# A decoder layer on one core: five of eight down-weight jobs quantised inside self-attention instead of in the opening stage

**Trace summary.** How to read it: one execution, slowest core, us unless ns; L and a number is a source line. 1 busy time by engine, 2 the same in 40 slices (tenths; PEclk the granted TensorE clock), 3 DMA queues, 4 the chain that set the end, 5 groups by cost and what they waited for, 6 DMA issues and landing times.

```text
span 1265.5 us, 25848 instructions
## 1 busy us (share of the span) xinstructions
PE 996.2 (79%) x7366; PEld 749.1 (59%) x7367; DVE 977.0 (77%) x2276; ACT 744.9 (59%) x1882; POOL 621.7 (49%) x813
## 2 busy tenths in 40 slices
PE   0334966861699899896899999983799999999990
PEld 0323433431477777773566667652688888888880
DVE  6894799999888888874688888856576777777773
ACT  4785634432288888882455655540466666666663
POOL 3897587777244444442255555544234334333333
PEclk9755978876788999987899999996899999999995
DMA  4953200000323333322122222230112122122124
GB/s 177 402 196 139 96 1 13 20 33 17 124 90 125 136 119 112 112 77 75 34 93 99 95 95 95 92 121 17 31 39 41 33 39 36 36 41 35 37 31 141
DMA packets 56028, 105.83 MB, mean 84 GB/s; under 512 B 10080, under 2 KB 41824, under 8 KB 55472
## 3 DMA queue, kind: packets, MB, share of 16 engines
q1 hardware_dynamic: 47872, 92.52, 20.9%
q0 software_dynamic: 8112, 12.78, 5.6%
HBM read 70.96 MB, written 34.32 MB: 83 GB/s over the span
## 4 chain that ended last, share of the span: by engine, by line
PE 50%; DVE 24%; issue 7%; POOL 4%; ACT 3%; DMA 2%; DVEq 0%; ACTq 0%; POOLq 0%; SPq 0%
PE banks L2014 15%; PE banks L2024 10%; DVE mix_sums L679 4%; PE banks L1380 4%; PE banks L1423 3%; PE banks L1402 3%; DVE whole_stat L232 2%; DVE whole_stat L233 2%; PE banks L1415 2%; DVE peak L1159 2%; PE banks L1372 2%; DVE carry L669 2%; DVE probs L1162 2%; DVE carry L666 2%; PE banks L913 1%
## 5 line engine op out<-in xcount | busy, mean ns | idle before, releaser
L2097 DVE SCALAR_TENSOR_TENSOR expert_gate<-banks,expert_steps,expert_chunk 128x128 f32<-128x128 f32 x546 | 166.1, 346 | 96.9 <-ACT expert_chunk L2059 95.0
L2014 PE MATMUL banks<-expert_parts,levels 128*128 128x128 bf16 x3276 | 228.9, 220 | 8.3 <-issue 5.5
L2014 PEld LDWEIGHTS banks<-expert_parts,levels 128*128 x3276 | 202.7, 98 | 49.1 <-issue 21.4
L2024 PE MATMUL banks<-down,up 128*128 x546 | 176.2, 406 | 0.0
L2059 ACT COPY expert_chunk<-banks 128x256 f32<-128x256 f32 x273 | 101.5, 372 | 103.4 <-PE banks L2014 103.4
L2154 POOL DMA_INDIRECT summed_d<-expert_y,expert_target x39 | 62.4, 1601 | 180.3 <-ACT expert_y L2069 170.8
L527 PE MATMUL banks<-x_turned,w_rkv 128*128 128x512 f32 (+1 forms) x192 | 100.8, 685 | 39.4 <-DVE weight L660 38.8
L2063 ACT ACTIVATE silu<-expert_gate,expert_steps 128x128 f32<-128x128 f32 x273 | 110.7, 406 | 16.2 <-DVE expert_gate L2097 16.0
L422 PE MATMUL banks<-consts,level 128*128 128x128 f32 x154 | 35.6, 424 | 87.1 <-POOL level L405 87.1
L1128 POOL TENSOR_TENSOR whole<-whole_level,whole_stat 128x896 bf16<-128x896 f32 x32 | 53.2, 1685 | 102.3 <-DVE whole_level L1199 102.3
L2104 DVE SCALAR_TENSOR_TENSOR up<-expert_gate,expert_steps,silu 128x128 f32<-128x128 f32 x273 | 94.0, 344 | 9.3 <-ACT silu L2063 9.3
(11 more groups left out here) (237 smaller groups left out, 2535.7 us busy)
## 6 DMA issues: line engine op xcount, KB each, us to landing
whole_raw<-in_weight_jobs SPq DMA_DIRECT2D x16, 896.0 KB, 4.9
raw<-in_weight_jobs SPq DMA_DIRECT2D x11, 896.0 KB, 5.5
numbers_d<-turned SPq DMA_DIRECT2D x11, 896.0 KB, 5.0
levels_d<-whole_t SPq DMA_DIRECT2D x16, 448.0 KB, 2.7
levels<-levels_d SPq DMA_DIRECT2D x16, 448.0 KB, 3.4
down<-numbers_d SPq DMA_DIRECT2D x16, 448.0 KB, 4.2
normed_d<-normed_parts SPq DMA_DIRECT2D x16, 192.0 KB, 1.9
attend_w<-numbers_d SPq DMA_DIRECT2D x3, 896.0 KB, 6.7
```

What stands on the lines that cost most here:

```text
L2014: last = pe.matmul(banks[:, at, (m * DC + c) * ROWS:(m * DC + c + 1) * ROWS], levels[:, bass.ds(expert * (2 * JOB) + (m * JOB + (f * DC + ...
L2024: last = pe.matmul(banks[:, Y + j, 0:D], up[j][:, f, :], down[:, bass.ds(expert * JOB + f * D, D)], start=(f == 0), stop=(f == FC - 1))
L2097: last = dve.scalar_tensor_tensor(out=gate[slot(j, f)][:, m, :], in0=halves(at)[:, m, 1, :], scalar=steps[j][:, m, 1, f:f + 1], in1=chunk[ ...
```

**Timings so far.**

| what | value |
|---|---|
| median time of 3 runs | 1266.79 us (1266.73 to 1269.02) |
| profiled execution, its own time | 1267.29 us |
| its span | 1265.5 us |
| PE busy in the span | 996.2 us (79%) |
| DVE busy | 977.0 us (77%) |
| ACT busy | 744.9 us (59%) |
| POOL busy | 621.7 us (49%) |
| DMA | 105.83 MB moved, 84 GB/s in the mean |

**Computes.**

```python
def qgroup(w):                       # 4-bit groups of 128 along the input dimension
    w2 = w.reshape(-1, 128)
    wmax, wmin = w2.max(-1, keepdims=True), w2.min(-1, keepdims=True)
    scales = clip(wmax - wmin, 1e-05, None) / 15
    base = clip(round(-wmin / scales), 0, 15)
    return ((clip(round(w2 / scales) + base, 0, 15) - base) * scales).reshape(w.shape)

x = layernorm(x + rwkv_mix(x))                  # forward and backward scan over 4 x 512 tokens
x = layernorm(x + cross_attention(x, ctx))
xn = rms(x, g1)                                 # 16 rows of 128 tokens, 256 wide
q, k, v = (xn @ qgroup(w).T for w in (w_q, w_k, w_v))
k, v = qgroup(k) before rope, qgroup(v)         # 8 query heads, 2 key heads of 128
h = x + causal_attention(rope(q), rope(k), v) @ qgroup(w_o).T
hn = rms(h, g2)
p = top 2 of softmax(hn @ w_gate.T), made to sum to 1
moe = sum over 8 experts of p_e * ((silu(hn @ qgroup(w1[e]).T) * (hn @ qgroup(w3[e]).T)) @ qgroup(w2[e]).T)
x = layernorm(h + moe)
```

**Modification.** Preparation makes six jobs: self-attention's three and the down weights of three experts. It clips a whole job in one DVE instruction between two constants, since the rounding's bias now holds each group's base, and POOL turns levels into numbers with two whole-job instructions (subtract the bias, multiply by the scale) instead of fourteen. The steps come from `group_range` and `group_bias`, which cross-attention uses already. The inputs of mixing are loaded in halves between the jobs, and cross-attention's weights are loaded in mixing. The other five jobs are made in self-attention, in place in the buffer `down`, each spread over several steps: range on DVE (half a job a step, steps 0 to 9), steps and clip on DVE (odd steps), rounding on ACT (half a job a step, steps 2 to 11), two instructions on POOL (steps 4 to 13), and transposes on PE with copies on ACT (seven tiles a step, steps 6 to 15). The loops of both stages are written out.

```diff
+LATE = 5
+PREPARED = NUMBERS - LATE
...
+    def load_mix_half(self, sp, src, dst, c):
+        sp.dma_start(dst[:, c, :], src[c * P:(c + 1) * P, :]).then_inc(self.mix_loads, 16)
+    def load_mix_small(self, sp):
         t = self.t
-        for src, dst in ((t["rkv_t"], self.w_rkv), (t["x_fwd_t"], self.x_turned[0]), (t["x_bwd_t"], self.x_turned[1]),
-                         (t["out_t"], self.w_out)):
-            sp.dma_start(dst[:, :, :], src.rearrange("(c p) n -> p c n", p=P)).then_inc(self.mix_loads, 16)
+        sp.dma_start(self.w_out[:, :, :], t["out_t"].rearrange("(c p) n -> p c n", p=P)).then_inc(self.mix_loads, 16)
         sp.dma_start(self.decay[:, :], t["decay"]).then_inc(self.mix_loads, 16)
         sp.dma_start(self.first[:, :], t["first"]).then_inc(self.mix_loads, 16)
         self.load_group(sp, 0)
...
-def group_steps(dve, st, a, groups):
...
-    TURNS = NUMBERS // 3 - 1
-    DVE_TILES = 10
-    def in_pipeline(emit, eng, st=None, per=None):
-        with eng.Fori(0, TURNS) as i:
...
+    k.dequantised = dequantised = k.semaphore("dequantised")
+    def in_pipeline(emit):
+        for n in range(PREPARED):
+            emit(n % 3, n, n // 3, PREPARED - 1 - n)
...
-        for n in range(2):
-            element(n, n, begin=True)
-        k.load_mix_inputs(sp)
-        k.load_cross_weights(sp)
-        with sp.Fori(0, TURNS) as i:
-            for d in range(3):
-                element((2 + d) % 3, 3 * i + 2 + d)
-        for n in range(3 * TURNS + 2, NUMBERS):
-            element(n % 3, n, more=False)
-        for n in range(NUMBERS - 2, NUMBERS):
+        for n in range(PREPARED):
+            if n + 3 < PREPARED:
+                sp.wait_ge(rounded, n + 1)
+                load(n % 3, n + 3)
+            if n == 0:
+                k.load_mix_half(sp, t["rkv_t"], k.w_rkv, 0)
+            if n == 1:
+                k.load_mix_half(sp, t["rkv_t"], k.w_rkv, 1)
+            if n == 2:
+                k.load_mix_half(sp, t["x_fwd_t"], k.x_turned[0], 0)
+                k.load_mix_half(sp, t["x_fwd_t"], k.x_turned[0], 1)
+                k.load_mix_small(sp)
+            if n == 3:
+                k.load_mix_half(sp, t["x_bwd_t"], k.x_turned[1], 0)
+                k.load_mix_half(sp, t["x_bwd_t"], k.x_turned[1], 1)
+            if n >= 2:
+                store((n - 2) % 3, n - 2)
...
-            group_steps(dve, st, stat[j], raw[j][:, :, :]).then_inc(scale_ready, 1)
+            group_range(dve, st, stat[j], raw[j][:, :, :])
+            group_bias(dve, st, stat[j], spaced).then_inc(scale_ready, 1)
         def element(j, n, i, more):
             if more:
                 steps_of((j + 1) % 3, n + 1, i + (j + 1) // 3)
             dve.wait_ge(rounded, n + 1)
-            for a in range(DVE_TILES):
-                last = dve.tensor_scalar(level[j][:, a, :], level[j][:, a, :], stat[j][:, LOW, a:a + 1],
-                                         stat[j][:, HIGH, a:a + 1], ALU.max, ALU.min)
-            last.then_inc(clipped, 1)
+            dve.tensor_scalar(level[j][:, :, :], level[j][:, :, :], MAGIC, MAGIC + LEVELS, ALU.max,
+                              ALU.min).then_inc(clipped, 1)
         dve.tensor_copy(k.ident16[:, :], k.ident).then_inc(k.s_fill, 1)
+        for j in range(3):
+            st.did(dve.memset(stat[j][:, SHIFT, :], MAGIC))
         steps_of(0, 0, 0)
-        st.done(1, 8)
-        in_pipeline(element, dve, st, 24)
+        in_pipeline(element)
...
-                last = act.activation(level[j][:, a, :], raw[j][:, a, :], ACT.Identity, bias=k.magic[:, :],
+                last = act.activation(level[j][:, a, :], raw[j][:, a, :], ACT.Identity, bias=stat[j][:, BIAS, a:a + 1],
                                       scale=stat[j][:, INV, a:a + 1])
...
     def gpsimd(pool):
+        st = k.steps["pool"]
         def element(j, n, i, more):
-            pool.wait_ge(rounded, n + 1)
+            pool.wait_ge(clipped, n + 1)
             pool.sem_inc(k.s_held, 1)
-            for a in range(DVE_TILES, TILES):
-                last = pool.tensor_scalar(level[j][:, a, :], level[j][:, a, :], stat[j][:, LOW, a:a + 1],
-                                          stat[j][:, HIGH, a:a + 1], ALU.max, ALU.min)
-            last.then_inc(pool_clipped, 1)
-            pool.wait_ge(clipped, n + 1)
-            pool.wait_ge(pool_clipped, n + 1)
+            st.did(pool.tensor_tensor(level[j][:, :, :], level[j][:, :, :], wide(stat[j][:, BIAS, :], P), ALU.subtract))
+            st.wait()
             pool.sem_inc(k.s_held, 1)
-            for a in range(TILES):
-                last = pool.tensor_scalar(level[j][:, a, :], level[j][:, a, :], -MAGIC,
-                                          stat[j][:, SCALE, a:a + 1], ALU.add, ALU.mult)
-            last.then_inc(dequantised, 1)
+            pool.tensor_tensor(level[j][:, :, :], level[j][:, :, :], wide(stat[j][:, SCALE, :], P),
+                               ALU.mult).then_inc(dequantised, 1)
...
         k.load_attend_weights(sp)
+        k.load_cross_weights(sp)
...
+    def in_steps(emit):
+        for n in range(B):
+            emit(n % 2, n, (n - 1) // 2, min(n, 2), min(B - 1 - n, 3))
+    HALF = (range(0, 8), range(8, TILES))
+    PARTS = ((range(0, 4), range(4, 7)), (range(7, 11), range(11, TILES)))
+    def job(q):
+        return PREPARED + q
+    def down_of(e):
+        return k.down[:, 2 * e:2 * e + 2, :].rearrange("p m (a b) -> p (m a) b", b=P)
+    def late(q):
+        return down_of(E - LATE + q)
...
+        def load_late(q):
+            sp.dma_start(late(q), t["weight_jobs"][PREPARED + q].rearrange("p (a b) -> p a b", a=TILES)).then_inc(k.raw_in[job(q) % 3], 16)
         def element(j, n, i, rows=True, res=True):
-            load_expert(j, n, i)
+            load_levels(n)
+            if n % 2 == 0 and n // 2 + 3 < LATE:
+                sp.wait_ge(late_peaked, n // 2 + 1)
+                load_late(n // 2 + 3)
...
+        load_row(0, 2)
+        load_late(0)
+        for n in range(3, 5):
             load_row(n % 2, n)
-        with sp.Fori(0, (B - 6) // 2) as i:
-            for j in range(2):
-                element(j, 2 * i + j, i)
-        for n in range(B - 6, B):
+        for q in range(1, 3):
+            load_late(q)
+        for e in range(E - LATE):
+            sp.dma_start(down_of(e), k.numbers_d[PREPARED - (E - LATE) + e].rearrange("p (a b) -> p a b", a=TILES)).then_inc(k.expert_loads, 16)
...
             for m in range(2):
+                if 6 <= n < 6 + 2 * LATE:
+                    pe.wait_ge(k.bank_read, BANKS_JOB * (PREPARED + 1) + 2 * (n - 6) + m + 1)
                 for a in range(4):
                     last = pe.transpose(banks[:, PROBS_T + m, a * P:(a + 1) * P], probs[:, 4 * m + a, :], k.ident)
...
+        def turn_late(q, part, n):
+            pe.wait_ge(k.dequantised, job(q) + 4)
+            for m in range(2):
+                pe.wait_ge(s["o_t_ready"], 2 * n + m + 1)
+                for at, a in enumerate(PARTS[part][m]):
+                    last = pe.transpose(banks[:, PROBS_T + m, at * P:(at + 1) * P], late(q)[:, a, :], k.ident)
+                last.then_inc(k.tiles_turned, 1)
         def step(j, n, i, prev, more):
             scores(n)
             if prev == 2:
                 turn_hn(j, n - 2)
+            if 6 <= n < 6 + 2 * LATE:
+                turn_late((n - 6) // 2, n % 2, n - 1)
             if more:
...
+        def round_late(q, part):
+            if part == 0:
+                act.wait_ge(k.scale_ready, job(q) + 1)
+            for a in HALF[part]:
+                last = act.activation(late(q)[:, a, :], late(q)[:, a, :], ACT.Identity, bias=late_stat[q % 3][:, BIAS, a:a + 1],
+                                      scale=late_stat[q % 3][:, INV, a:a + 1])
+            if part == 1:
+                last.then_inc(k.rounded, 1)
+        def take_late(q, part):
+            for m in range(2):
+                act.wait_ge(k.tiles_turned, BANKS_JOB * job(q) + 2 * part + m + 1)
+                tiles = PARTS[part][m]
+                act.copy(late(q)[:, tiles.start:tiles.stop, :], banks[:, PROBS_T + m, 0:len(tiles) * P].rearrange(
+                    "p (a b) -> p a b", a=len(tiles))).then_inc(k.bank_read, 1)
         def step(j, n, i, prev, more):
+            if n >= 2 and (n - 2) // 2 < LATE:
+                round_late((n - 2) // 2, n % 2)
...
                 take_x(n + 2)
+            if 6 <= n < 6 + 2 * LATE:
+                take_late((n - 6) // 2, n % 2)
             take_probs(n)
...
+        def shift_late(q):
+            pool.wait_ge(k.clipped, job(q) + 1)
+            st.did(pool.tensor_tensor(late(q), late(q), wide(late_stat[q % 3][:, BIAS, :], P), ALU.subtract))
+        def scale_late(q):
+            st.wait()
+            pool.tensor_tensor(late(q), late(q), wide(late_stat[q % 3][:, SCALE, :], P), ALU.mult).then_inc(k.dequantised, 1)
         def step(j, n, i, prev, more):
+            if 4 <= n < 4 + 2 * LATE:
+                if more >= 2 and prev:
```

(170 more changed lines are left out.)

**Outcome.** The kernel now needs 2.4% less time.

The changed kernel takes 1239.3 us in the median (1237.02 to 1242.1), against 1267.9 us before: a ratio of 0.9764 (0.9736 to 0.9792). The profiled execution took 1237.02 us, with a span of 1234.8 us.

A forecast was written before the change was run, and what follows sets the result against it. Mixing waits for preparation, paced by DVE; self-attention steps have PE nearly full and DVE waiting only 1.19 us. 1266.8 - 50 (preparation) + 27 (self-attention) = 1243.8, called 1243 us, between 1224 and 1258.

The forecast's parts named there:

- 50 us less in preparation: Preparation: five jobs fewer and a cheaper recipe, with the first jobs still waiting for loads, counted as -50 us.
- Five jobs fewer: Preparation: each job costs DVE a turn of 8.55 us, so five fewer take away 42.8 us.
- The cheaper recipe for the six that stay: Preparation: one clip and six small steps replace ten clips and eight steps; 1.2 us less a turn, 7 us in all.
- DVE sets the pace: Preparation: DVE is the engine that sets the pace, at a turn of 8.55 us a job.
- The first jobs still wait for their loads.: Preparation: the first jobs' waits for loads remain, so the stage is counted at -50 us.
- The price in self-attention: Self-attention: the five jobs moved there add 27 us together.
- The ranges: Self-attention: half a range on DVE ahead of the reciprocal, about 0.8 us in each of ten steps, +8 us.
- PE's transposes: Self-attention: seven extra, 0.9 us a step, hide behind DVE until its work ends, then show some, +2 us.
- The steps and clips: Self-attention: DVE does a job's steps and clip in five odd steps, estimated 3.4 us each, +17 us.
- POOL's and ACT's shares: Self-attention: POOL's added product falls into the 4.00 us it waited, ACT's rounding into its own gaps.
- The way to a slower kernel: Self-attention: engines' additions chain, twelve steps grow 4.6 us each, +55 against -50, 1272 us; slower given 0.08.

**Why the prediction came out right, and which of its steps missed.**

The forecast was 1243 us, as 50 us less in preparation and 27 us more in self-attention; the kernel took 1239.3 us. The main cause is as forecast: mixing could begin only when preparation had stored its last job, and this store now ends at 74.2 us instead of 126.8 us. Self-attention, which got the five jobs, grew from 285.7 to 307.9 us. The sum, -52.6 + 22.3, is nearly the whole difference of the spans, -30.7 us. With all eleven jobs put back into preparation, and the rest of the change kept, the kernel took 1254.8 us, preparation ended at 112.6 us and self-attention took 285.8 us as before.

- **Five jobs fewer, forecast at 5 x 8.55 = 42.8 us.** About right, in the order in which it was counted: jobs first, then the recipe of the six that stay. With the old recipe put back and the five jobs still out, preparation ended at 80.7 us, 46.1 us earlier than before; 4.4 of these are the wait for a load treated below, which leaves 41.7 us for the jobs. With the new recipe kept, putting the jobs back cost 38.4 us, five turns of 7.67 us: what a job is worth depends on the recipe beside it.
- **The cheaper recipe for the six that stay, forecast at 7 us.** Right in size: with the old recipe alone put back preparation ended 6.5 us later. That DVE sets the pace no longer says enough: the new turn is two products of POOL (3.18 us each, 0.18 between) and 1.13 us in which POOL waits for DVE's clip, 7.67 us in all, and part of DVE's busy time in it is a clip held up by a product.
- **"The first jobs still wait for their loads."** True of the first job (4.3 us), but of the sixth this step failed. Before, SyncE issued mixing's inputs and cross-attention's weights in one run after the fifth load, from 27 to 48 us, and DVE idled 4.38 us for the sixth job. In halves between the jobs, with cross-attention's weights later, this wait is gone. With the loads in one go again, in the new kernel, DVE idled 9.30 us and preparation ended 8.5 us later. The forecast counted nothing for this. So preparation's 52.6 us are about 41.7 for the jobs, 6.5 for the recipe and 4.4 for the load, where the forecast had 42.8, 7 and nothing.
- **The price in self-attention, forecast at 27 us, was 22.3 us.** From the start of the second row's scores to the start of the last row's the stage grew by 20.88 us (212.08 to 232.96), and this stretch repeated within 0.03 us in kernels that differ in preparation alone, so the parts are read from it. That DVE makes most of the price was right: without DVE's late work 13.25 of the 20.88 us went, where the forecast gave DVE 25. The ranges were put at 8 us and are worth 7.9, but not as 0.8 us in each of ten steps: without them a pair of steps ahead of PE's transposes lost 2.25 us and a pair with transposes 1.03. The steps and clips were the mis-sized term: put at 17 us, worth 5.3 with the ranges gone. A job's steps and clip took 2.3 us (from 651.92 to 654.21 us in one step), not the 3.4 us estimated (8.55 less 4.0 less 1 is in fact 3.55), and not all of that lengthened a step: DVE's own wait for the scores, 1.19 us before, was gone in the step after it.
- **PE's transposes, forecast at 2 us, cost 4.15 us of that stretch.** Without them a pair of steps with DVE's late work hardly changed (33.93 us against 34.25), and the last five steps lost 0.5 to 0.8 us each. The two causes overlap: without the transposes the stretch was still 16.73 us longer than before, without DVE's late work 7.63, together 24.36, where both at once cost 20.88.
- **POOL's and ACT's shares fall into their gaps.** Right as far as the runs show: they took on 31.8 and 34.8 us. With DVE's part gone, and theirs still there, the stretch was 7.63 us longer than before, and 6.7 of these fall in its last nine steps, all with PE's transposes. Whether their part costs something beside DVE's late work was not tried. The way to a slower kernel, all engines' additions one behind another at 1272 us, did not come about.

That 27 us came near 22.3 is in part luck. The term for steps and clips was more than three times too large; transposes that cost twice their price, and 3.5 us that went with neither cause alone (20.88 - 13.25 - 4.15), made up for part of it.

How DVE's work reaches the end is read from the trace: DVE is in order, and a job's steps and clip stand ahead of the sum that makes `hidden`. In a step that follows such work the masked scores start 0.96 us later after the scores than before (3.14 against 2.18 us), and PE, in order too, waits 1.26 us for the normed row. The ranges act in another place: in a step with half a range ahead of the reciprocal, POOL's product of the probabilities began 9.46 us after the scores (646.27 - 636.81), where it was 8.20 us before (661.50 - 653.30). That another order would save this was not tried.

In preparation DVE's clip of 1792 elements took 1.09 us with POOL idle. Started 1.57 us into POOL's product it took 2.57 us and ended 0.96 us after the product's end; a product that started during a clip took 3.81 us instead of 3.18. The Trainium skill, on the page "SBUF — State Buffer", section "Who interferes with whom", says that a DVE instruction in a two-port mode, which `tensor_scalar` can enter, and a GpSimd instruction take one pair of ports in turn, and that the one that came second is blocked for the whole of the first. The trace agrees: clip and products stand one behind another in the 7.67 us of a turn.

**What to carry to other kernels.**

Work that holds up the next stage is worth moving into a later stage whose critical engine is another, even at a price: 38.4 us left preparation and 22.3 us came back, though the engines took on over 100 us of busy time between them. Price the additions to a full step by engine and by place: what stands in order ahead of work that the critical engine waits for shows, what runs in a gap does not, and two causes that delay the same step do not add up. Keep a long run of loads for later stages from standing ahead of the load that the running stage needs next: issue it in pieces, or later. Which of the two did it here was not parted.

**What was not expected of the hardware.**

Two things had not been expected. The clip and POOL's products exclude one another (1.09 us alone, 2.57 us behind a product), so the recipe with whole-job instructions is paced by their sum and not by the busier engine. And SyncE itself is held up when it issues many loads: one issue of 256 KB took 5.46 us in the kernel with all inputs at once, where the next one of that size took 0.58 us, and the load behind them, wanted at 45.3 us (37.61 and a turn of 7.67), went out at 47.35 us. What holds SyncE up was not tried.
